# Four-column interleave of the transposed attention matrix in the second layer of a two-layer attention kernel

**Profiler page.** One profiled execution on the slowest core, in us unless ns is written; L12 is line 12 of the kernel. 1 busy time (PEld: TensorE's weight loads), 2 busy tenths in 40 slices (PEclk: granted clock), 3 DMA queues, 4 the chain that ended last, 5 costly groups with the idle time before them and its releaser, 6 DMA issues. The chain is left out here.

```text
span 7946.2 us, 193906 instructions
## 1 busy us (share of the span) xinstructions
PE 7674.3 (97%) x74372; PEld 5867.1 (74%) x74372; DVE 5891.0 (74%) x8561; ACT 4120.0 (52%) x8995; POOL 1553.4 (20%) x1298
## 2 busy tenths in 40 slices
PE   7999999999999999999988999999999999999999
PEld 5777777777777777777766787787788778778777
DVE  6878787888878787888866667667767676766675
ACT  4555555555555555555544454445445445545543
POOL 1111111111111111111112222222222222222222
PEclk9999999999999999999998999999999999999999
DMA  1110101011111101011111122112212212221221
GB/s 41 38 48 24 48 24 48 24 48 33 40 46 26 48 24 48 24 48 31 42 36 55 49 70 75 57 56 75 67 47 73 75 53 60 75 66 48 75 70 48
DMA packets 95559, 394.69 MB, mean 50 GB/s; under 512 B 14066, under 2 KB 14962, under 8 KB 88883
## 3 DMA queue, kind: packets, MB, share of 16 engines
q1 hardware_dynamic: 95026, 387.29, 17.4%
HBM read 233.09 MB, written 154.14 MB: 49 GB/s over the span
## 5 line engine op out<-in xcount | busy, mean ns | idle before, releaser
L944 DVE STREAM_TRANSPOSE t<-z 96x2784 f32<-96x2784 f32 x384 | 1168.7, 3062 | 519.1 <-PE l_bank L979 436.4
L979 PE MATMUL l_bank<-t,v 96*32 96x87 f32 x21504 | 1322.6, 366 | 16.1 <-DVE t L944 16.1
L955 PEld LDWEIGHTS l_bank<-wv,xn 96*96 96x96 f32 x14336 | 1235.2, 165 | 88.5 <-ACT v L963 45.1
L955 PE MATMUL l_bank<-wv,xn 96*96 96x96 f32 x14336 | 1271.9, 249 | 29.4 <-ACT v L963 29.4
L979 PEld LDWEIGHTS l_bank<-t,v 96*32 96x32 f32 x21504 | 1132.3, 134 | 183.9 <-issue 35.9
L358 POOL TENSOR_TENSOR prob<-prob,rtotal 128x1176 f32<-128x1176 f32 x256 | 559.1, 2184 | 3568.4 <-DVE rtotal L353 3568.4
L240 PE MATMUL l_bank<-xn,wqkv 96*128 96x392 f32 (+1 forms) x3072 | 1080.0, 498 | 45.4 <-ACT q L251 41.8
L938 ACT ACTIVATE z<-a 32x252 f32<-32x252 f32 (+1 forms) x2304 | 928.6, 403 | 372.9 <-DVE t L944 189.6
L240 PEld LDWEIGHTS l_bank<-xn,wqkv 96*128 96x128 f32 (+1 forms) x3072 | 569.5, 189 | 532.8 <-ACT q L251 61.9
L274 PE MATMUL l_bank<-wqkv,xn 96*128 96x192 f32 (+1 forms) x4096 | 781.7, 332 | 0.0
L988 ACT ACTIVATE o<-l_bank 96x435 f32<-96x435 f32 (+1 forms) x768 | 384.9, 510 | 731.3 <-PE l_bank L979 729.7
(11 more groups left out here) (96 smaller groups left out, 10378.2 us busy)
## 6 DMA issues: line engine op xcount, KB each, us to landing
rows<-x_scratch SPq DMA_DIRECT2D x512, 294.0 KB, 3.6
x<-in_x SPq DMA_DIRECT2D x32, 2352.0 KB, 13.0
x_scratch<-x SPq DMA_DIRECT2D x32, 2352.0 KB, 10.6
out<-rows SPq DMA_DIRECT2D x256, 294.0 KB, 3.0
wqkv<-in_w_qkv SPq DMA_DIRECT2D x1, 436.5 KB
wa<-in_w_a SPq DMA_DIRECT2D x1, 364.5 KB, 3.4
mask_sb<-in_mask SPq DMA_DIRECT2D x1, 196.0 KB
rel_sb<-in_rel SPq DMA_DIRECT2D x1, 147.0 KB
```

The lines of the kernel that those rows point to most:

```text
L944: dve.transpose(t[:, hs % TSLOTS, :], z[:, hs % ZSLOTS, :]).then_inc(t_ready, 1)
L955: mm = pe.matmul(VB[kb % 2][0:CH, k * CH:(k + 1) * CH], xn[:, s, kc, f, 2 * row:2 * row + K, :].rearrange("p r x -> p (r x)"), wv[:, kc, c ...
L979: mm = pe.matmul(OB[kb][32 * h:32 * h + 32, k * TC:(k + 1) * TC], v[:, row, HD * h:HD * (h + 1)], turned[:, :, row], start=True, stop=True)
```

**Old kernel.**

- time, median of 3 (lowest, highest): 7950.88 us (7947.93, 7953.17)
- the profiled execution: its own time, its span: 7947.97 us, 7946.2 us
- TensorE matmul busy: 7674.3 us, 97%
- VectorE busy: 5891.0 us, 74%
- ScalarE busy: 4120.0 us, 52%
- GpSimd busy: 1553.4 us, 20%
- mean granted TensorE clock: 0.995

**Reference program.**

```python
def outlook(x, Wv, Wa, ba, Wp, bp):          # K = 3, STRIDE = 2, PAD = 1, HEADS = 6, HEAD_DIM = 32
    h = w = 28
    v = x @ Wv
    vp = pad(v, 1)
    patches = stack([vp[:, i:i + 2*h:2, j:j + 2*w:2, :] for i in range(3) for j in range(3)], axis=3)
    patches = patches.reshape(Bn, h*w, 9, HEADS, HEAD_DIM)
    pooled = x.reshape(Bn, h, 2, w, 2, C).mean(axis=(2, 4))
    a = pooled.reshape(Bn, h*w, C) @ Wa + ba
    a = softmax(a.reshape(Bn, h*w, HEADS, 9, 9) * HEAD_DIM ** -0.5, axis=-1)
    out = einsum('bnhpq,bnqhd->bnphd', a, patches)
    # the nine outputs of every position are added back onto the image (acc[...] += out[..., idx, :])
    return y @ Wp + bp

x = x + window_attention(_gn(x), ...)
x = x + outlook(_gn(x), ...)
```

**Change tried.**

`t` and `z` are padded from 87 blocks of 32 to 88, and the index of a block is split into 22 groups of four. The transpose writes element i of block 4m + b to word (m x 32 + i) x 4 + b: neighbouring elements of a block are now four words apart. The matmul of a row reads 22 groups of four neighbouring words, 128 words apart, 88 columns in place of 87, and its output takes 88 columns of the bank; ScalarE's copy out of PSUM leaves the 88th out. To make room in SBUF the small matrix `gmat`, which is used only at the start of the layer, becomes a view of the first words of `o`.

```diff
--- before.py
+++ after.py
@@ -46,6 +46,8 @@
 RAS = 60
 XT = 2 * HALF + 1
 TC = K * XT
+TB = 4
+TP = -(-TC // TB) * TB
 AH = HC * KK * KK
 BN = 6
 STAT_STEPS = 16 + 2 + 4 + 3
@@ -699,7 +701,6 @@
         ba = sb("ba", [128, AH])
         wp_sb = sb("wp1", [CH, NC, C])
         bp = sb("bp1", [CH, NC])
-        gmat = sb("gmat1", [CH, CH])
         norm = sb("norm1", [CH, 2, B, NC])
         xn = sb("xn1", [CH, 2, NC, 2, RAS, SX])
         y = sb("y", [CH, NC, RAS, RAS])
@@ -707,10 +708,11 @@
         pooled = sb("pooled", [CH, NC, HALF, 2, IP])
         a = sb("a", [128, HALF, AH])
         total = sb("total1", [128, HALF, HC * KK])
-        z = sb("z", [CH, ZSLOTS, TC * SX])
-        t = sb("t", [CH, TSLOTS, TC * IP])
+        z = sb("z", [CH, ZSLOTS, TP * SX])
+        t = sb("t", [CH, TSLOTS, TP * IP])
         v = sb("v", [CH, HN, CH])
         o = sb("o1", [CH, HN, TC])
+        gmat = o[:, :, :].rearrange("p i n -> p (i n)")[:, 0:CH]
 
         consts, zeroed, passed = sem("consts1"), sem("zeroed1"), sem("passed1")
         normed = sem("normed")
@@ -941,7 +943,8 @@
 
             dve.wait_ge(z_ready, K * (NH * i + hs + 1))
             past(dve, o_raw, NB * (NG * i + hs // HC))
-            dve.transpose(t[:, hs % TSLOTS, :], z[:, hs % ZSLOTS, :]).then_inc(t_ready, 1)
+            dve.transpose(t[:, hs % TSLOTS, :].rearrange("p (m i b) -> p m b i", i=IP, b=TB),
+                          z[:, hs % ZSLOTS, :].rearrange("p (m b x) -> p m b x", b=TB, x=SX)).then_inc(t_ready, 1)
 
         def pe_values(pe, i, g, s):
 
@@ -975,9 +978,9 @@
                     pe.wait_ge(o_ready, NB * (NG * i + g - 1) + kb + 1)
                 for k, row in enumerate(bank_rows[kb]):
                     for h in range(HC):
-                        turned = t[:, (HC * g + h) % TSLOTS, :].rearrange("p (n i) -> p n i", i=IP)
-                        mm = pe.matmul(OB[kb][32 * h:32 * h + 32, k * TC:(k + 1) * TC],
-                                       v[:, row, HD * h:HD * (h + 1)], turned[:, :, row],
+                        turned = t[:, (HC * g + h) % TSLOTS, :].rearrange("p (m i b) -> p m i b", i=IP, b=TB)
+                        mm = pe.matmul(OB[kb][32 * h:32 * h + 32, k * TP:(k + 1) * TP],
+                                       v[:, row, HD * h:HD * (h + 1)], turned[:, :, row, :],
                                        start=True, stop=True)
                 mm.then_inc(o_raw, 1)
 
@@ -985,8 +988,8 @@
             past(act, o_raw, NB * (NG * i + g) + kb + 1)
             past(act, folded, FOLDS * i + FOLDED[g])
             r = bank_rows[kb]
-            act.activation(o[:, r.start:r.stop, :].rearrange("p i n -> p (i n)"),
-                           OB[kb][0:CH, 0:len(r) * TC], ACT.Copy).then_inc(o_ready, 1)
+            act.activation(o[:, r.start:r.stop, :],
+                           OB[kb][0:CH, 0:len(r) * TP].rearrange("p (i n) -> p i n", n=TP)[:, :, 0:TC], ACT.Copy).then_inc(o_ready, 1)
 
         def pool_fold(pool, i, g):
```

**After the run.**

| | before | after |
|---|---|---|
| time, median (lowest, highest) | 7951.99 us (7947.93, 7953.17) | 8321.3 us (8304.19, 8335.45) |
| span of the profiled execution | 7946.2 us | 8322.3 us |
| TensorE matmul busy | 7674.3 us | 7363.0 us |
| VectorE busy | 5891.0 us | 6752.1 us |
| mean granted TensorE clock | 0.995 | 0.932 |

What follows compares the result with a forecast made beforehand. TensorE was taken to set the second layer's pace, with transposes exposed between bursts. Per image +22.5 + 5 - 10 = +17 us, taken as +15, x 32 = +480 us: 8420 us predicted, range 7550 to 8850.

Steps and rivals of the forecast that it cites:

- That reading every 32nd word slows the matmuls, and groups of four mend it: Second layer's bursts: reading one word in 32 is slow at 61.5 ns a matmul; groups of four reach about 49 ns.
- How much the burst gains: Each burst of 168 matmuls falls from 10.3 to about 7.8 us, 320 us gained in all.
- That the transposes are exposed: Between bursts: the third transpose ends 0.4 us before the next burst, so every delay there is exposed.
- the size of the gaps: Between bursts: three transposes at about 5.8 us take 17.4 us instead of 10.2, +7.5 us three times an image.
- That VectorE falls behind under the projection: Under the 22.9 us projection VectorE owes three transposes and sixteen residual adds, 27.3 us: about +5 us an image.
- The sum: Per image +22.5 + 5 - 10 = +17 us, less some overlap +15, x 32 = +480 us.
- some overlap: Allowance in the per-image total, lowering +17 us to about +15 us.
- The other side: Transpose's write not slowed by its step, staying at 3.1 us; about 7600 us; faster was given 0.35.

**Why the prediction was right on the side and a little high.**

The main cause of the slowdown is the transpose's write. With a 16-byte step between neighbouring results a transpose takes 5.25 us, where a contiguous write of the same 2816 words takes 3.09 us. No burst of matmuls can start before three transposes are done, and in the second and third gap between the bursts of an image they fill 15.5 of 15.6 us; before, those gaps were 10.1 us. With the write alone made contiguous again, the kernel took 7478 us; with the strided write alone, 8631 us; before it took 7950 us, and with both halves of the change 8321 us.

1. **That reading every 32nd word slows the matmuls, and groups of four mend it: right.** The burst of 168 matmuls took 10.3 us with single words, whichever way the transpose wrote, and 4.4 us with groups of four at full clock.

2. **How much the burst gains: mis-sized, and the main step that made the forecast high.** The prediction took the pace of another small matmul of the kernel, 49 ns "or slightly less", and so a burst of 7.8 us and a gain of 10 us an image. (168 x 49 ns is 8.2 us; 7.8 us is a pace of 46 ns.) That matmul's pace said nothing of these: with a contiguous write the burst runs at 4.4 us / 168 = 26 ns a matmul. An estimate from another row comes near it: a matmul of 243 columns in half of the array takes 105 ns where two can run side by side, so 105 x 2 / 243 = 0.86 ns a column, and with three heads side by side 88 x 0.86 / 3 = 25 ns. In the changed kernel the mean burst is 6.68 us, a gain of 4 x (10.33 - 6.68) = 14.6 us an image.

3. **A cost that the prediction did not have: the clock.** Waiting for the transposes, TensorE falls to the lower level of its clock. In one image the burst at a granted clock of 1.00 takes 4.9 us and the one at 0.58 7.3 us, and length times clock is 4.2 to 4.6 us for all four bursts. With the contiguous write the bursts' busy time is 558.1 / 19656 = 28.4 ns a matmul, 611 us in all; in the changed kernel it is 854 us. So 244 us of the faster reads' worth are not had where the transposes are slow. The single-word reads pay no such price: with the strided write and the old reads the bursts took 10.3 us at granted clocks of 0.76 to 0.89, as they did at 1.00 before. The Trainium skill (TensorE: Matmul & The Clock Gate, "HAM oscillation") tells of the same pattern, a kernel whose TensorE waits between bursts and pays for it in clock; the trace agrees for the grouped reads.

4. **That the transposes are exposed: right; the size of the gaps came out by luck.** Before, the third transpose ended 0.4 us before the next burst. Now TensorE waits for it at each of the three gaps inside an image. The gaps grew from 30.5 to 51.7 us in sum, +21.2; +22.5 was forecast. Two errors met there. The transpose took 5.25 us and not 5.8, so the second and third gap grew by 5.6 and 5.5 us and not 7.5. The 5.8 us came from the pooling operation, 575 ns for 196 elements, or 2 ns an element once 150 ns are set aside; reckoned the same way the transpose's write costs 1.8 ns. The pooling operation itself took 493 ns in the changed kernel, 1.75 ns an element, so part of its 575 ns was not the price of its step. And the first gap grew by 10.1 us: the shorter burst ends before VectorE has normalized its rows, which it then does beside GpSimd's copies, 5.12 us for four operations where eight took 2.44 us under the longer burst. The prediction had no such term. Even with contiguous transposes the first gap grew by 7.2 us. The Trainium skill (SBUF — State Buffer, "Who interferes with whom") says that such operations of VectorE can take the ports that it shares with GpSimd, and that the later one then waits; the trace agrees with that, and no run here separates the two engines.

5. **That VectorE falls behind under the projection: right, its size in part by luck.** From the end of the fourth burst to the next image's first one it was 44.6 us and is 49.5 us, +5.0 against +5 forecast, and the first burst waits 4.1 us there for VectorE's last residual adds. But the three transposes and sixteen adds take 24.6 us in the image at 6127 us and not 27.3. VectorE begins them 1.6 us after the projection's start and stands idle 3.2 us among them, 2.4 for the projection's banks and 0.8 for `z`, which the forecast had not counted.

6. **The sum.** Forecast +22.5 + 5 - 10 = 17, taken as +15 us an image, +480 us. Measured on the mean of the 32 images: +21.2 + 5.0 - 14.6 = 11.6 us, x 32 = 370 us, where the times differ by 369 us. Of the 3.4 us between 15 and 11.6 the burst is 4.6 and the gaps are 1.3; the 2.5 us that were taken off for "some overlap", from no row, work the other way. Two small slips don't matter to this: 17.4 - 10.2 is 7.2 and not 7.5 us a gap, and 7951 + 480 is 8431 and not 8420 us.

7. **The other side**, a write not slowed by its step, at about 7600 us: the kernel with the contiguous write took 7478 us. There the bursts gained 708 us where 320 were forecast, and the first gap cost 232 us where nothing was.

The halves don't add up: -472 and +681 us make +209, and together they cost +371 us, 162 us more. The grouped reads are worth 472 us where the transposes are fast: 708 us in the bursts less 232 us in the first gap make 476. They are worth 310 us where the transposes are slow: 467 us in the bursts less 153 us in the first gap make 314. So the bursts gain about 240 us less, which is the clock of point 3, and the first gap takes about 80 us less away.

**What to carry to other kernels.**

When a layout change moves a stride from one engine's reads to another's writes, price both sides and ask who waits between them: here 128 bursts gained 3.7 us each and 384 transposes lost 2.2 us each, but the transposes come three in a row where nothing else is left to do. A gain on an engine that then has to wait is worth less than its own duration: other work that it used to cover comes out (the normalization in the first gap), and its clock falls. A lower clock costs only what the clock was pacing: the bursts with grouped reads, not those with single words. And a pace taken over from another operation should be one whose limit is known: a small matmul at 49 ns said nothing of how fast three side by side could go.

**What the runs showed of the hardware that was not expected.**

- VectorE's 32 x 32 transpose of 2816 words took 3.09 us with results contiguous or 8 bytes apart, 5.25 us at 16 bytes and 5.30 us at 32 bytes: 1.10 against 1.86 and 1.88 ns an element. No other step was measured.
- A matmul's moving operand in float32: bursts of 168 (three heads side by side) took 10.3 us with single words, 7.1 us with pairs and 4.4 us with groups of four, all at a granted clock of 1.00. The groups lay 128, 256 and 512 bytes apart, so the runs don't separate the size of a group from the distance between groups.
- With single words the burst took 10.3 us at granted clocks of 0.76 to 0.89 too: the clock did not pace it.
- While the matmuls read pairs, operations of other engines that touch SBUF were up to 2.5 times as long (row sums 554 to 1384 ns, ScalarE's copies 535 to 935 ns). With the single words before and with groups of four at full clock, the same operations took 554 to 558 and 535 to 550 ns. What the engines contend for was not settled. So groups of two, whose transposes are as fast as contiguous ones, end at 7981 us, as slow as the kernel before.
